# Two more steps of the recurrence (29 and 39) compute their W x term from x' instead of loading it

## What was changed

Steps 29 and 39 join `REDO`, which grows from 17 to 19 steps; 28, 29, 30 and 38, 39, 40 are now each three such steps in a row. The rows of rsqrt values for the two are fetched by four more small transfers, so that L334 issues 8 in place of 4, and ScalarE waits for all 8.

```diff
-    REDO = list(range(SLOTS, L - TAIL, 2))
+    EXTRA = [29, 39]
+    EVENS = list(range(SLOTS, L - TAIL, 2))
+    REDO = sorted(EVENS + EXTRA)
...
-                for t in range(TPS):
-                    first = TPS * REDO[0] + t + PAIR_B
-                    rows = raw[first:first + 2 * TPS * (len(REDO) - 1) + 1:2 * TPS, 1, :]
-                    for at in (0, SQ):
-                        sp.dma_start(rse_rows[t][at:at + len(REDO), :], rows).then_inc(rse_raw, 16)
+                for steps, place in ((EVENS, 0), (EXTRA, len(EVENS))):
+                    for t in range(TPS):
+                        first = TPS * steps[0] + t + PAIR_B
+                        gap = TPS * (steps[1] - steps[0])
+                        rows = raw[first:first + gap * (len(steps) - 1) + 1:gap, 1, :]
+                        for at in (place, SQ + place):
+                            sp.dma_start(rse_rows[t][at:at + len(steps), :], rows).then_inc(rse_raw, 16)
...
+                row = (EVENS + EXTRA).index(REDO[i])
                 for t in range(TPS):
-                    mm = pe.matmul(banks[4 + 2 * (i % 2) + t][:, :], row_pick[:, i:i + 1].to_broadcast([RP, C]),
+                    mm = pe.matmul(banks[4 + 2 * (i % 2) + t][:, :], row_pick[:, row:row + 1].to_broadcast([RP, C]),
                                    rse_parts[t], start=True, stop=True)
...
-            act.wait_ge(rse_raw, 16 * 2 * TPS)
+            act.wait_ge(rse_raw, 16 * 4 * TPS)
```

## The program it belongs to

```python
# x: (4, 128, 128, 128) = batch, channels, H, W; the recurrence runs over 64 steps of 1024 columns
x = x + conv_block(layernorm_over_channels(x))        # this result is called x' below
t = to_tokens(x)

# recurrence branch
Wx = einsum('bti,hi->bth', layernorm(t), W)           # layernorm has no gain, only mean and variance
mean, var = Wx over all tokens
Wx = (Wx - mean) * rsqrt(var + 1e-5) * gamma + beta
def step(y, wx_t):
    y = sigmoid(wx_t + y @ V.T)
    return y, y
y0 = 0; ys = scan(step, y0, Wx over its steps)
out = from_tokens(t + ys)
```

## Where the time went without the edit

| what | before |
|---|---|
| time of the three runs, median | 1517.92 us |
| time of the profiled execution | 1518.35 us |
| its span | 1516.5 us |
| PE busy over the span | 1479.7 us (98%) |
| DVE, ACT, POOL busy | 1343.0, 1341.0, 1133.8 us |
| ScalarE idle just before L925, at the end of phase 1, until GpSimd's L1002 | 3.66 us |
| the four row loads of L334, from first to last issue's end | 1.66 us |
| step loads and stores in phase 2 | 512 KB each |

### One profiled run, no edit

How to read it: one execution, slowest core, us unless ns; L and a number is a source line. 1 busy time by engine, 2 the same in 40 slices (tenths; PEclk the granted TensorE clock), 3 DMA queues, 4 the chain that set the end, 5 groups by cost and what they waited for, 6 DMA issues and landing times.

```text
span 1516.5 us, 33269 instructions
## 1 busy us (share of the span) xinstructions
PE 1479.7 (98%) x6567; PEld 1020.9 (67%) x6567; DVE 1343.0 (89%) x5705; ACT 1341.0 (88%) x2751; POOL 1133.8 (75%) x1070
## 2 busy tenths in 40 slices
PE   4999999999999999999999999999999999799998
PEld 3666666666666666666666666666666666477775
DVE  5899999999999999999999999999999997696548
ACT  4999999999999999999999999999999997586567
POOL 7777777777777777777777777777777775359887
PEclk6999999999999999999999999999999999999999
DMA  3455545555545555455554455666676554599998
GB/s 108 130 156 168 165 153 154 153 166 166 148 159 153 165 166 154 154 156 160 166 157 154 155 159 180 208 204 213 210 219 190 188 179 152 194 374 418 419 415 341
DMA packets 126949, 296.73 MB, mean 196 GB/s; under 512 B 21620, under 2 KB 21748, under 8 KB 126904
## 3 DMA queue, kind: packets, MB, share of 16 engines
q1 hardware_dynamic: 126184, 295.39, 59.0%
q10 hardware_dynamic: 720, 0.86, 0.2%
HBM read 194.98 MB, written 101.20 MB: 195 GB/s over the span
## 4 chain that ended last, share of the span: by engine, by line
PE 93%; DVE 3%; DMA 1%; POOL 1%; issue 1%; ACT 1%; ACTq 0%; SPq 0%; DVEq 0%; POOLq 0%
PE bank L434 29%; PE bank L413 11%; PE bank L418 10%; PE bank L420 10%; PE bank L419 10%; PE bank L425 7%; PE bank L489 7%; PE bank L524 6%; PE bank L551 2%; PE bank L552 2%; DVE bank L773 1%; PE bank L536 1%; DVE ahead L815 0%; DMA arena<-in_whiten 0%; ACT arena L884 0%
## 5 line engine op out<-in xcount | busy, mean ns | idle before, releaser
L434 PE MATMUL bank<-arena,value_T 128*128 128x512 f32 x1024 | 481.5, 592 | 0.4 <-DVE arena L727 0.4
L1044 POOL TENSOR_TENSOR arena<-arena,ln_rows 128x512 f32<-128x512 f32 x128 | 164.9, 1288 | 231.5 <-ACT arena L884 231.5
L592 DVE BATCH_NORM_STATS2 st<-arena 128x6 f32<-128x128 f32 x1536 | 317.1, 273 | 12.2 <-POOL arena L1047 5.9
L418 PE MATMUL bank<-y_hi,key_lo 128*128 128x512 f32 x512 | 323.7, 632 | 0.0
L434 PEld LDWEIGHTS bank<-arena,value_T 128*128 128x128 f32 x1024 | 183.9, 190 | 134.1 <-issue 122.6
L413 PE MATMUL bank<-ident,arena 128*128 128x128 f32 x1536 | 233.2, 275 | 10.3 <-ACT arena L891 7.8
L1005 POOL TENSOR_TENSOR rs_b<-veps_b,neg_half 128x8 f32<-128x8 f32 x130 | 214.2, 1648 | 10.2
L884 ACT ACTIVATE arena<-arena,shift,rs_a 128x128 f32<-128x128 f32 x512 | 209.9, 483 | 12.2 <-DVE shift L656 9.9
L413 PEld LDWEIGHTS bank<-ident,arena 128*128 128x128 f32 x1536 | 187.9, 142 | 47.9 <-ACT arena L891 14.8
L891 ACT ACTIVATE arena<-arena,shift,rs_a 128x128 f32<-128x128 f32 x512 | 210.1, 484 | 1.8 <-DVE shift L672 1.8
L1029 POOL TENSOR_TENSOR rs_a<-veps_a,neg_half 128x8 f32<-128x8 f32 x121 | 198.2, 1638 | 13.8 <-POOL veps_a L1025 6.5
(11 more groups left out here) (178 smaller groups left out, 3060.3 us busy)
## 6 DMA issues: line engine op xcount, KB each, us to landing
arena<-rs_rows SPq DMA_DIRECT2D x130, 512.0 KB, 4.9
arena<-in_x_t SPq DMA_DIRECT2D x128, 256.0 KB, 4.8
arena<-in_x_c SPq DMA_DIRECT2D x128, 256.0 KB, 5.2
x_prime<-arena SPq DMA_DIRECT2D x128, 256.0 KB, 2.0
w_x<-arena SPq DMA_DIRECT2D x128, 256.0 KB, 5.0
ahead<-x_prime SPq DMA_DIRECT2D x40, 512.0 KB, 6.4
out<-ahead SPq DMA_DIRECT2D x40, 512.0 KB, 7.2
arena<-x_prime SPq DMA_DIRECT2D x24, 512.0 KB, 8.4
```

The lines of the kernel that those rows point to most:

```text
L418: pe.matmul(bank, lo, m_hi, start=True, stop=False)
L434: return pe.matmul(p_kv[:, :], value_T[:, j * C:(j + 1) * C], hid[j], start=(j == 0), stop=(j == HB - 1))
L592: s_ = dve.bn_stats(st[k][:, 6 * j:6 * j + 6], tile[:, j * C:(j + 1) * C])
```

## Expected

The prediction took TensorE alone to bound steps 18 to 50. It added 4.4 us for both steps, and nothing for spared loads, to 1517.9 us: 1522.3 us, range 1520.4 to 1523.8.

## Measured

Change in run time: +0.34%.

| | before | after |
|---|---|---|
| median of 8 runs each | 1517.88 us | 1523.2 us |
| ratio, 95% interval | | 1.0034 (1.0025 to 1.0044) |
| profiled execution | 1518.35 us | 1522.96 us |
| its span | 1516.5 us | 1521.2 us |

What follows compares the result with a forecast made beforehand.

Steps and rivals of the forecast that it cites:

- TensorE is the path here: Steps 18 to 50: the chain of waits is TensorE alone, busy through all 6.17 us of a loaded-and-made pair.
- two signs: Steps 18 to 50: waits made of TensorE alone, and TensorE busy all 6.17 us per pair against VectorE's 3.03 us.
- 2.19 us more a step, and some switching, 4.4 us for both: Steps 29 and 39 on TensorE: 0.65 us spread plus 3.46 us passes replace 1.92 us; 2.1 to 2.3 us each.
- the 0.13 us: First group's bubble of a made step: goes away behind another made step, perhaps once more behind the early spread.
- the switches: TensorE switching between spread and step: may give some 0.2 us back as idle time.
- The two loads spared are worth 2.5 us of transfer time and none of the launch: Two loads of 524,288 bytes at 417 GB/s: 2.5 us of transfer time, counted as nothing because no engine there waits.
- The end does not absorb the delay: Behind step 50: GpSimd adds without a gap, 2.46 us a step, until 1509.2 us; all of it moves later together.
- The four more row loads end inside 3.66 us of ScalarE's idle time: Before ScalarE's next link: the four added row loads end within its 3.66 us of idle time.
- The rival of the forecast: Full transfer engines set the 6.17 us pair's pace: end 2.5 us earlier, 1515.4 us; chance of faster by over 0.2%: 0.05.

## Review

### Why the prediction was right

The forecast was 1522.3 us, in a range of 1520.4 to 1523.8 us, slower with a chance of 0.85; measured were 1523.2 us against 1517.9.

**Main cause.** Each of the two steps that now make their w_x ("made" steps, against "loaded" ones) puts 2.3 us more on TensorE, which alone sets the pace from step 18 to step 50. Each has one more spread, the pair of products that lays a row of rsqrt values over all partitions, and two products for each group of 256 columns in place of one. The trace shows TensorE's time from step 17 to step 50 grow from 103.69 to 108.29 us, 4.60 us, and every later link moved with it. When the number of made steps was left at 17 and only their places were changed to three in a row, that time was 103.48 us; when the loads of the two steps were put back into the changed kernel, it stayed at 108.28 us. With two made steps less it was 99.19 us. So it is the number of made steps, neither their neighbourhood nor the transfers. TensorE's granted clock was 1.00 in this stretch before and after.

**"TensorE is the path here."** Right. The forecast named two signs, a chain of waits made of TensorE alone and TensorE busy for 6.17 of 6.17 us in a pair of steps. Only the first is good evidence. From 1486 us on, over the last ten steps, TensorE also reads as busy all the time (6.00 of 6.00 us between 1496 and 1502 us), although the chain of waits there is VectorE, with four operations of 1.78 us a step. The Trainium skill (Perfetto Trace Analysis, Identifying the Most-Contended Engine) calls the busy share of matmuls a poor measure of how close TensorE is to its limit, because pipelined instructions look smaller in the trace. This trace agrees that the share misleads, here by reading full where another engine set the pace. What tells is who waits for whom: between 1385 and 1470 us of the kernel before, the products of a made step follow each other every 0.43 us and wait for no other engine, except for the weight load of the first one behind a loaded step (0.27 us for ScalarE), while ScalarE waited for them in 42 of the 56 groups of made steps.

**"2.19 us more a step, and some switching, 4.4 us for both."** The mechanism was right, the size a little low: 4.60 us. The step was put together as one spread of 0.65 us, plus eight passes (3.46 us), less the 1.92 us of a loaded step. The trace adds what was left vague. Behind a spread the first product of a made step takes 0.63 us, behind a loaded step 0.56, behind a made step 0.43. For the first added step, 29, this costs 0.07 us at step 26 (a spread now stands in front of it) and 0.20 us at step 29, and 0.13 us come back at step 30, which follows a made step directly: 2.19 + 0.07 + 0.20 - 0.13 = 2.33 us from rounded rows, where the whole stretch gives 4.60 / 2 = 2.30. The forecast had the 0.13 us right behind a made step, and allowed some 0.2 us for the switches, which took 0.27. Its guess that the 0.13 us might go a second time, behind the early spread, was wrong: that product became 0.07 us longer.

**"The two loads spared are worth 2.5 us of transfer time and none of the launch."** Right. When only the two loads were taken out of the kernel before, the launch took 1517.5 us against 1517.9, and TensorE needed 103.64 us for the same steps. Over the recurrence steps that TensorE paces, the transfer engines read 1.03 before the change and after it: a full share says that they work without a pause, not that someone waits for them. The loads run up to 18 steps ahead, and no computing engine's wait named one. What was spared came out as free transfer time at the end: between 1496 and 1502 us the share was 0.51, and 0.72 with the two loads put back into the changed kernel. The rest of the way from the 0.98 before comes from the later schedule, as the stores wait for GpSimd's additions.

**"The end does not absorb the delay."** Right: GpSimd's 27 us of additions behind step 50 began 4.6 us later, the last link of the computation came at 1518.2 instead of 1513.7 us, and the profiled execution was 4.6 us longer.

**"The four more row loads end inside 3.66 us of ScalarE's idle time."** The trace bears it out: in the changed kernel ScalarE waited for the rows until 1308.4 us, and behind its work on them it still sat idle for 4.02 us, until GpSimd's result, before its next link. Step 17 began at 1376.33 us, before at 1376.31.

**What stays open.** The medians lie 5.3 us apart, the profiled executions 4.6: the one of the kernel before took 0.5 us more than its median, the one of the kernel after 0.2 us less. These 0.7 us are inside the interval of 3.8 to 6.7 us, and no run here assigns them.

**The rival of the forecast** was that the transfers set the pace, and that the kernel gets faster by 2.5 us. It is wrong for this change, but it was nearer than the chance of 0.05 made it look. With two made steps less than before and two loads more, the steps took 4.5 us less and yet the launch took 1518.4 us: the transfers were full (1.03) past the end of the computation, and the wait for the last stores ended 4.6 us behind the last link of the computation, where it was 0.6 us before. The kernel before stood some 3 us (an estimate from the two traces) from the point where the transfers take over. The change trades transfer time for TensorE time, and it started on the side where TensorE time is the one that is paid for.

### What to carry to other kernels

In this kernel, computing a value instead of loading it could pay only while the transfers set the pace. Find out which limit binds by who waits for whom, not by which engine reads as full, since both read as full here. Where two limits lie close together, look at both directions of a trade between them: here 4.6 us more of TensorE showed in full, and 4.5 us less brought the launch nothing that can be measured. Compare stretches of the chain between the same two steps, which here agreed to 0.1 us where TensorE's work was the same, while whole launches of one kernel scattered by 1.5 to 3.8 us.

### What the runs showed of the hardware

- The transfer engines held 412 to 419 GB/s (share 1.02 to 1.03) for 120 us on end in the kernel before, with TensorE, GpSimd and the others at work. The Trainium skill (DMA: Bandwidth & Descriptors, Where 436 GB/s comes from) puts the ceiling of the 16 ports at 435 GB/s; at 418 GB/s the trace reaches 96% of it.
- In three of the traces (loads put back into the changed kernel; made steps moved; two made steps less) the span ends 3.1 to 3.3 us behind SyncE's wait for the last store, in the other three 2.2 to 2.3 us. The same three, and only they, show near their end one packet of a queue that the profile marks as instruction. Whether it costs the microsecond was not tried.
